# Three small attentions as one unrolled pipeline, with maxima subtracted in PSUM and outputs divided

**Profile.** The page is one execution under the profiler, slowest core; times in us unless marked ns, Lnnn a source line. Parts: engine busy times, 40 slices in busy tenths (PEclk is TensorE's granted clock), DMA queues, the critical chain, the costliest instruction groups (busy, mean ns, idle before and its releaser), DMA issues. The chain is left out here.

```text
span 3149.7 us, 75554 instructions
## 1 busy us (share of the span) xinstructions
PE 2430.9 (77%) x28887; PEld 1699.9 (54%) x28887; DVE 2401.5 (76%) x5003; ACT 1600.5 (51%) x2708; POOL 1622.0 (51%) x1350
## 2 busy tenths in 40 slices
PE   3555546766665787869994899999697799999789
PEld 2444444544444555647772566666464466666545
DVE  5999987999995999965775888788343788888544
ACT  3554545544442666636772555555442455555444
POOL 3545535544442666645773766666211666666422
PEclk9887778888885998879996999999898999999989
DMA  3000001000000000000000000000010000000021
GB/s 103 12 10 10 8 1 31 17 10 15 11 1 11 15 14 10 8 8 18 22 12 18 1 2 0 0 0 1 22 31 27 1 2 0 0 0 1 9 57 50
DMA packets 64753, 44.87 MB, mean 14 GB/s; under 512 B 43936, under 2 KB 53280, under 8 KB 64416
## 3 DMA queue, kind: packets, MB, share of 16 engines
q1 hardware_dynamic: 64544, 42.00, 4.8%
HBM read 29.47 MB, written 4.19 MB: 11 GB/s over the span
## 5 line engine op out<-in xcount | busy, mean ns | idle before, releaser
L569 POOL TENSOR_TENSOR A_pr<-A_pr,A_rec 128x2048 f32<-128x2048 f32 x96 | 347.5, 3620 | 548.1 <-DVE A_rec L723 548.1
L863 PE MATMUL PS<-ident,A_pr 128*128 128x128 f32 x1536 | 281.0, 344 | 230.9 <-POOL A_pr L569 212.6
L863 PEld LDWEIGHTS PS<-ident,A_pr 128*128 128x128 f32 x1536 | 237.2, 181 | 247.2 <-POOL A_pr L569 227.7
L815 ACT ACTIVATE A_pr<-A_pr 128x2048 f32<-128x2048 f32 x96 | 183.6, 1912 | 325.2 <-DVE A_pr L680 324.6
L1584 POOL TENSOR_TENSOR wa_qk<-wa_qk,wa_y 128x1024 f32<-128x1024 f32 x128 | 243.8, 1904 | 162.2 <-DVE wa_y L1612 162.2
L1589 POOL TENSOR_TENSOR wa_qk<-wa_qk,wa_tb 128x1024 f32<-128x1024 f32 x128 | 302.3, 2362 | 48.0 <-DVE wa_tb L1660 47.6
L1763 PE MATMUL PS<-wa_wqkv,hT 128*128 128x512 f32 x512 | 264.2, 641 | 69.8 <-ACT hT L1707 35.6
L1573 POOL TENSOR_TENSOR h<-h,wa_rden 128x512 f32<-128x512 f32 x128 | 133.7, 1044 | 223.0 <-DVE wa_rden L1646 222.9
L678 DVE TENSOR_REDUCE A_mx<-PS 128x32 f32<-128x2048 f32 x96 | 216.7, 2257 | 32.8 <-PE PS L916 32.2
L721 DVE TENSOR_REDUCE A_sums<-A_pr 128x32 f32<-128x2048 f32 x96 | 218.4, 2275 | 6.0 <-ACT A_pr L815 5.8
L680 DVE TENSOR_TENSOR A_pr<-PS,A_mx 128x2048 f32<-128x2048 f32 x96 | 220.0, 2292 | 3.3
(11 more groups left out here) (272 smaller groups left out, 6179.1 us busy)
## 6 DMA issues: line engine op xcount, KB each, us to landing
A_cg<-ctx_t SPq DMA_DIRECT2D x48, 256.0 KB, 2.7
dl_cg<-ctx_t SPq DMA_DIRECT2D x16, 256.0 KB, 2.7
gf_hs<-Y SPq DMA_DIRECT2D x32, 128.0 KB
y_rows<-gf_xo SPq DMA_DIRECT2D x16, 256.0 KB, 2.3
gf_hs<-Y SPq DMA_DIRECT2D x64, 63.0 KB
A_mraw<-mask_batch SPq DMA_DIRECT2D x16, 128.0 KB, 2.2
early<-weights SPq DMA_DIRECT2D x1, 1860.0 KB, 18.9
wa_wqkv<-weights SPq DMA_DIRECT2D x2, 768.0 KB, 4.2
```

The source lines that it names most:

```text
L569: nc.gpsimd.tensor_tensor(q, q, rec[n % 2][:, :].unsqueeze(2).to_broadcast([P, 32, SEQ]), ALU.mult).then_inc(sa["pn"], 1)
L815: nc.scalar.activation(pr[n % 2][:, :], pr[n % 2][:, :], ACT.Exp, scale=score_scale).then_inc(sa["exp"], 1)
L863: op = nc.tensor.transpose(PTP[:, c * P:(c + 1) * P], pr[k % 2][:, :].rearrange("p (r t m c) -> p r t m c", r=Q4, t=2, m=2)[:, pair // 2, ...
```

**Starting point.**

| what | value |
|---|---|
| time, median of 3 (lowest, highest) | 3150.67 us (3148.21, 3151.62) |
| the profiled execution: time, span | 3151.51 us, 3149.7 us |
| mean granted TensorE clock | 0.898 |
| TensorE busy | 2430.9 us (77%) |
| VectorE busy | 2401.5 us (76%) |
| ScalarE busy | 1600.5 us (51%) |
| GpSimd busy | 1622.0 us (51%) |
| last operation of the third small attention begins | 1399.85 us |

**Reference program.**

```python
h = layernorm(x)
q, k, v = h @ Wq, ctx @ Wk, ctx @ Wv       # layer 0: no projections
s = (q . k per head) * scale               # masked in layers 1 and 2
x = x + softmax(s) @ v @ Wo + bo
h = layernorm(x)
# layer 0: x += int8-quantised h @ int8 weights, scales put back
# layer 1: x += (h @ We + be) * gate, for tokens that fit an expert's capacity (8 experts)
# layer 2: x += h filtered by a sparse spectrum, as one 128x128 matrix, + bias
```

**Modification.** The three stages become one pipeline over 48 groups, fully unrolled. Steps of neighbouring groups are interleaved in a fixed order on each engine; a group is now four units of 128x1024 scores (two PSUM banks each, two pairs in turn). What a unit does:

- Masks are multiplied in from transposed mask rows against an identity of 64 rows; then come the scores, with `start` and `stop` so that more can be added.
- VectorE takes the negated maxima from PSUM (128x16) and splits them into two bf16 parts. TensorE transposes these (64 rows), ScalarE copies them, and TensorE adds them to the scores in PSUM by a product with a matrix of ones and zeros (`expand`).
- ScalarE's exponential reads PSUM and writes SBUF. The probabilities are not divided. They are transposed and copied in 128x1024 pieces through one pair of banks.
- The values carry a column of ones per head, so the product gives outputs (64 queries x 18 columns) and sums together. VectorE takes reciprocals of the sums and multiplies 128x256 outputs. The outputs are transposed, copied and projected; the sum with `X` reads PSUM directly.
- The feed-forward result is read from PSUM by VectorE; biases of layers 1 and 2 are added by products; the second normalisation is done on ScalarE. `Y` serves as room for probabilities; weights are loaded in another order; masks come transposed from the host.

```diff
-                                nc.vector.tensor_tensor(R, S, mx[:, :].unsqueeze(2).to_broadcast([P, 32, SEQ]),
-                                                        ALU.subtract).then_inc(sa["sub"], 1)
...
-                                nc.vector.tensor_reduce(sums[:, :], R, op=ALU.add, axis=AX).then_inc(sa["sum"], 1)
...
-                                nc.gpsimd.tensor_tensor(q, q, rec[n % 2][:, :].unsqueeze(2).to_broadcast([P, 32, SEQ]),
-                                                        ALU.mult).then_inc(sa["pn"], 1)
...
+                        def maxima(u, g):
+                            after(dve, f"S{u}", g)
+                            nc.vector.tensor_reduce(nmx[u][:, :, :].rearrange("p r n -> p (r n)"),
+                                                    SC[u % 2].rearrange("p (n k) -> p n k", k=SEQ), op=ALU.max, axis=AX,
+                                                    negate=True).then_inc(at[f"mx{u}"], 1)
...
+                            nc.vector.tensor_copy(sp_[u][:, :, 0:8], nmx[u][:, :, :]).then_inc(at[f"hi{u}"], 1)
+                            after(dve, f"hi{u}", g)
+                            nc.vector.tensor_tensor(sp_[u][:, :, 8:16], nmx[u][:, :, :], sp_[u][:, :, 0:8], ALU.subtract
+                                                    ).then_inc(at[f"sp{u}"], 1)
...
+                            nc.vector.reciprocal(rec[h_][:, :, :], attended(h_)[:, :, 16:18]).then_inc(at[f"rc{h_}"], 1)
...
+                        def exponentials(u, g):
+                            after(act, f"nA{u}", g)
+                            after(act, f"PT{u}", g - 1)
+                            nc.scalar.activation(pr[u], SC[u % 2], ACT.Exp, scale=SCALES[kind(g)]).then_inc(at[f"ex{u}"], 1)
...
+                            for r in range(2):
+                                m = slice(32 * r, 32 * r + 16)
+                                op = nc.tensor.matmul(bank[:, r, :].rearrange("p (n k) -> p n k", k=SEQ), nT[u][m, :], expand[m, :, :],
+                                                      start=False, stop=True, skip_group_check=True)
+                            op.then_inc(at[f"nA{u}"], 1)
...
+                                            op = nc.tensor.matmul(
+                                                out_[SEQ * b:SEQ * (b + 1), t, pair, :],
+                                                pT[u][:, r, t, m, SEQ * b:SEQ * (b + 1)],
+                                                vb[g % 2][:, 4 * h_ + 2 * t + b, pair, :], start=True, stop=True)
...
         stages = [
-            lambda: small_attention("A0", False, False, 1.0 / math.sqrt(SMALL_DIM), 0, int8=True),
-            lambda: small_attention("A1", True, False, 1.0 / math.sqrt(D), 1, routed=True),
-            lambda: small_attention("A2", True, True, 1.0 / math.sqrt(SMALL_DIM), 2, spectral=True),
+            small_attentions,
             decoder_layer]
```

More of the change, by code:

```diff
@@ new lines, in small_attentions, with live, after, after_last @@
+        def small_attentions():
+            TOTAL = 3 * GROUPS
+            KINDS = ("A0", "A1", "A2")
+            SCALES = (1.0 / math.sqrt(SMALL_DIM), 1.0 / math.sqrt(D), 1.0 / math.sqrt(SMALL_DIM))
+            UNITS = range(4)
+            HALF = range(2)
+            E = EXPERTS
+            everywhere = ["bn1", "ag1", "ve1", "rs1", "nm1", "HT", "HTc", "kb", "bn2", "ag2", "ve2", "rs2", "nb2", "nm2", "T2",
+                          "T2c", "FO", "FX"]
+            for u in UNITS:
+                everywhere += [f"{n}{u}" for n in ("S", "mx", "hi", "sp", "nT", "nTc", "nA", "ex", "PT", "PTc", "AV")]
+            for h_ in HALF:
+                everywhere += [f"{n}{h_}" for n in ("V", "vb", "rc", "ml", "oT", "oTc", "OU", "xb", "X")]
+            spans = {n: (0, TOTAL) for n in everywhere}
+            spans.update({n: (GROUPS, TOTAL) for n in ("Q", "Qc", "K", "Kc")})
+            spans.update({n: (0, GROUPS) for n in ("am", "sc", "qrec", "rnd", "clip", "qn", "FXa")})
+            spans.update({n: (GROUPS, 2 * GROUPS) for n in ("mk", "lg", "lgc", "lm", "ch1", "exq", "eq", "tm", "ch2", "ct", "ctc",
+                                                            "den", "gate", "pos", "run", "keep", "kp", "ad")})
+            at = {n: sem("sa_" + n) for n in spans}
+            sa_cg = [sem(f"sa_context{l}") for l in range(LANES)]
+            sa_mk = [sem(f"sa_mask{l}") for l in range(LANES)]
+            def live(g, name="S0"):
+                return spans[name][0] <= g < spans[name][1]
+            def after(eng, name, g):
+                if live(g, name):
+                    eng.wait_ge(at[name], g - spans[name][0] + 1)
+            def after_last(eng, g, readers):
+                for name, lag in readers:
+                    if live(g - lag, name):
+                        after(eng, name, g - lag)
+                        return
+            def kind(g):
+                return g // GROUPS
+            def rows(t, g, a=0, n=T):
+                first = T * (g % GROUPS) + a
+                return t[:, first:first + n, :]
+            def row(t, g, k):
+                return t[:, T * (g % GROUPS) + k, :]
+            def by_tile(ap):
+                return ap.rearrange("p (t c) -> p t c", t=T)
@@ L391, in small_attention @@
             with ExitStack() as c:
                 def sb(n, shape, dt=F32):
[L393 to L397, removed]
+                    return c.enter_context(nc.sbuf_tensor(f"sa_{n}", shape, dt))
@@ new lines, in small_attentions, with _ @@
+                run = sb("run", [P, E])
+                lm, den, gate, tm, kp, cf = (sb(n, [P, T]) for n in ("lm", "den", "gate", "tm", "kp", "cf"))
+                pre = {n: sem("sa_pre_" + n) for n in ("mask", "dve", "pe", "zero")}
+                with nc.Block() as block:
+                    @block.sync
+                    def _(sp):
+                        for b in range(2):
+                            sp.dma_start(mall_raw[SEQ * b:SEQ * (b + 1), :], mask2T).then_inc(pre["mask"], 16)
+                        sp.wait_ge(pre["mask"], 32)
@@ new lines, in _, with context_loaded, weights_loaded, rows_are_final @@
+                        sp.wait_ge(rest_loaded, 16)
+                    def context_loaded(eng, g):
+                        eng.wait_ge(sa_cg[g % 2], 16 * (g // 2 + 1))
+                    def weights_loaded(eng, g):
+                        if g == GROUPS:
+                            eng.wait_ge(rest_loaded, 16)
+                    def rows_are_final(eng, g):
+                        if g == 0:
+                            eng.wait_ge(x_loaded[0], 16)
+                        elif g == T:
+                            eng.wait_ge(x_loaded[1], 16)
+                        after(eng, "FXa", g - GROUPS)
+                        if kind(g) == 2:
+                            after(eng, "FX", g - GROUPS)
@@ new lines, in rs1, with rs2, make_kb @@
+                        def rs1(g):
+                            inverse_root(1, g, g % 2)
+                        def rs2(g):
+                            inverse_root(2, g, 2 + g % 2)
+                        def make_kb(g):
+                            for u in UNITS:
+                                after(pool, f"S{u}", g - 2)
+                            if kind(g):
+                                after(pool, "Kc", g)
+                                src = kT[g % 2]
+                            else:
+                                context_loaded(pool, g)
+                                src = cg[g % 2]
+                            for j in range(Q4):
+                                op = nc.gpsimd.tensor_scalar(
+                                    kb[g % 2][:, :, j, :], src[:, :].rearrange("p (b k) -> p b k", b=NB),
+                                    bk[kind(g)], w["head_cols"][:, j:j + 1], ALU.add, ALU.mult)
+                            op.then_inc(at["kb"], 1)
@@ new lines, in make_xb, with make_FXa @@
+                        def make_xb(h_, g):
+                            rows_are_final(pool, g)
+                            weights_loaded(pool, g)
+                            after(pool, f"X{h_}", g - 1)
+                            bo = (w["A0_bo"], w["A1_bo"], bo2[:, :])[kind(g)]
+                            nc.gpsimd.tensor_tensor(xb[h_][:, :, :], rows(X, g, 2 * h_, 2), all_tiles(bo, 2), ALU.add
+                                                    ).then_inc(at[f"xb{h_}"], 1)
+                        def make_FXa(g):
+                            after(pool, "FX", g)
+                            nc.gpsimd.tensor_tensor(rows(X, g), rows(X, g), tmp[:, :, :], ALU.add).then_inc(at["FXa"], 1)
@@ new lines, in moments, with bn1, ag1 @@
+                        def moments(k, g, a):
+                            after(dve, f"bn{k}", g)
+                            for t in range(T):
+                                op = nc.vector.bn_aggr(mv[a][:, t, :], st[a][:, t, :])
+                            op.then_inc(at[f"ag{k}"], 1)
+                        def bn1(g):
```

(126 more changed lines are left out.)

1142 lines of the change are left out of this document (532 added, 610 removed), and 9 rows, old and new, of the table start.

**Estimate beforehand.** TensorE was to become the limit: 48 groups at 21.5 us take 1032 us, plus 30 for filling and draining, said to be 313 us less than before. Forecast 2835 us, between 2720 and 2950 us.

**Outcome.** The kernel now needs 10.0% less time.

| | before | after |
|---|---|---|
| time, median (lowest, highest), us | 3150.73 (3148.21, 3151.62) | 2834.32 (2830.11, 2838.16) |
| ratio, 95% interval | | 0.8997 [0.8981, 0.9012] |
| span of the profiled execution, us | 3149.7 | 2836.4 |
| mean granted TensorE clock | 0.898 | 0.969 |
| TensorE busy, us | 2430.9 (77%) | 2550.1 (90%) |

By the medians the kernel takes 316.4 us less. The two profiled executions differ by 313.3 us, and before the next stage begins 314.2 us are gone (1401.7 less 1087.5), so the rest of the span is the same to 1 us.

The account below looks back on a forecast made before the run.

Parts of the forecast that it names:

- VectorE's full passes over the scores: Small attentions: two of three go, subtraction (2.29 us a half group) and sum (2.27 us), about 9.1 us a group.
- 28.5 us a group: Kernel before, three small attentions: their 48 groups were taken at roughly this pace each, seams included.
- term of 30 us for filling and draining: Pipeline's ends: 30 us added for filling and draining once instead of three times.
- 18 us of work a group in the first attention and 21 to 22 in the others: TensorE after the change: estimated work a group, making it the limiting engine.
- 21.5 us a group: Small attentions after the change: expected pace with some waiting, 1032 us for 48 groups.
- 1750 us left untouched: Rest of the kernel after the three stages, which end at about 1400 us: taken as unchanged.
- VectorE was put at 18 to 19 us a group: First attention: VectorE's remaining work with maxima, small splits, output divisions and PSUM operands; less in the others.
- ScalarE was put at 16: Small attentions: ScalarE still exponentiates and copies transposed probabilities, some 16 us a group.
- TensorE's terms: Small attentions: from 14.5 to 20 us a group, less value transposes and half the mask product, plus maxima and output work.
- The division on GpSimd: Small attentions: division of all probabilities (3.62 us a half) goes, and with it the chain softmax, division, transposition.
- The way to the other side: Small attentions: maxima hand-offs stall the in-order engines, 29.5 us a group, kernel near 3190 us; slower given 0.05.
- chain of 14 us: Small attentions: probability transposes' one PSUM pair, shared with five other products, about 14 us, below the limit but tight.

**Why the prediction came out right.**

**The main cause.** In the kernel before, VectorE's full passes over the scores set the pace. The change takes two of the three away, and VectorE's work in the small attentions fell from 1217 to 746 us. Two kernels show the cause from both sides. The kernel before, with nothing but the sum over its probabilities left out, took 2966.6 us in place of 3150.2, 184 us less, 58 to 64 us in each of the three attentions. And with sums over 128x1024 numbers put back on VectorE, eight a group and read by nobody, the changed kernel took 3077.8 us in place of 2834.3: 243 of the 316 us were lost again, though a part of this is TensorE's clock (below).

**The second cause is the seams.** By VectorE's maxima, of the 314 us 184 come from the first two attentions, 128 from the two seams between attentions (63.0 and 78.3 us before, 6.0 and 7.2 now) and 12 from the end of the last; the third attention became 9 us longer. The prediction had the seams only inside its 28.5 us a group and in a term of 30 us for filling and draining. When the changed pipeline was cut into three, it took 90 us more by its ratio (0.9282, interval 0.9238 to 0.9325), with 34 and 38 us more at the two seams. What made the seams of the kernel before longer still was not run.

**Which engine limits next.** The prediction said TensorE, with 18 us of work a group in the first attention and 21 to 22 in the others. In the second and third TensorE is busy for nearly the whole of 23.0 and 22.1 us a group. That this is a limit of throughput is shown by two kernels. With all the work kept but the waits on the maxima's way cut, the time stayed (2829.1 us, ratio 0.8972 with the interval 0.8947 to 0.8997, against 0.8997 with 0.8981 to 0.9012). With the transposition, copy and subtraction of the maxima left out, 2.5 us of TensorE's work a group, it fell to 2776.9 us, by 2.2 and 1.9 us a group in the second and third attention. In the first attention the busy time came to 18.0 us a group as forecast (266.05 us for 14.75 groups), but taking TensorE's work away gained nothing there. With VectorE busy for 219 of the 240 us from 80 to 320 us and TensorE for 230, both are near their limit, and which one sets the pace stays open.

In the third attention nothing was gained: it took 338.9 us before and 347.9 now. TensorE's busy time there rose from 270 to 345 us, so its added work now fills the stretch, while the kernel before with the sum alone left out needed 279.8 us for it.

The Trainium skill, "Perfetto Trace Analysis", section "Identifying the Most-Contended Engine", warns that the busy time of matrix products does not tell how near TensorE is to its peak rate, and names in its place the share of peak arithmetic reached and the weight loads' busy share. Here the loads were busy for 188 of 260 us in the second attention and the products for 259. For the other question, whether TensorE sets the pace, the products' busy share gave the right sign: taking work away brought back nearly its busy time. The share of peak arithmetic was not worked out here.

**The sum.** It had 21.5 us a group, 48 groups, and 30 us for filling and draining, which make 1062 us, and from this it came to 313 us less. Measured were 21.4 us a group on average (19.0, 23.0, 22.1) and 316 us less. The agreement is partly luck:
- The sum does not close. 1062 us and the 1750 us left untouched make 2812, not 2835; 313 us less needs stages that end at 1375 us before, and they ended at 1401.7.
- Filling and draining was put too low by about the same amount: the new stage ended at 1087.5 us, which is 61 us more than 48 groups of 21.4. The two slips nearly cancel.
- VectorE was put at 18 to 19 us a group in the first attention. It has 15.8 (232.86 us for 14.75 groups). ScalarE was put at 16 and has 13.6 there.
- The clock was left out. TensorE's terms were taken from rows at a granted clock of 0.81 to 0.86; in the changed kernel it is 0.99. From 40 to 320 us a transposition of probabilities took 388 ns on average before and 293 now. So TensorE's added work was larger than the estimate in busy time shows, and the higher clock paid for a part of it. Its old work was also read a little low: counted by VectorE's maxima it was 14.5, 21.0 and 18.8 us a group, not 14.5 to 20.

**The clock is a part of the gain.** With the sums put back on VectorE, TensorE issued 2492 products in 280 us in place of 3742 and was busy nearly as long (258 against 266 us), at a granted clock of 0.70 in place of 1.00, a mixture of its two levels of 1.2 and 2.4 GHz. The Trainium skill, "TensorE: Matmul & The Clock Gate", section "HAM oscillation — how this bites in real kernels", describes pauses that bring the slow clock, so that the work after them runs slow. The trace agrees in direction: TensorE stood idle for 22 of 280 us with the sums and for 14 without. No single pause was tied to a fall of the clock, and the last section has a stretch that does not fit. In the kernel without the transposition, copy and subtraction of the maxima the clock may have worked against the saving: in the first attention, which gained nothing, TensorE was busy for 176 of 200 us at a clock of 0.89 in place of 193 at 1.00.

**The division on GpSimd** was counted as gone with no price of its own. It had one: in the kernel before, with the sum already left out, dropping the division too saved another 90 us (2966.6 to 2876.7). 60 us of this came in the second attention, not because TensorE waited for the division (1.9 us in 308) but because VectorE's own small operations ran beside it: a subtraction of 128x32 numbers took 2988 ns in the median and 191 without the division, and VectorE's work in that attention fell from 364.2 to 302.4 us at the same number of instructions. In the first attention, where TensorE's transpositions had waited 79.9 us in 400, it gave 22 us.

**The parts do not add.** 184 us for the sum, 90 for the division and 90 for the seams already come to more than 316, without the pass of subtraction. They were found in different kernels, and the added work on TensorE takes some back, as the third attention shows. How much the subtraction alone was worth was not run.

**The way to the other side** was that the hand-offs of the maxima between VectorE, TensorE and ScalarE would stall the engines. Cutting the waits gained 5 us, within the spread. That the one pair of PSUM banks for probabilities and five other products makes a chain of 14 us was an estimate; no run tested it.

**What to carry to other kernels.**

When an engine's full passes set the pace, count what each pass costs and look for another engine that can do it as a by-product of work it does anyway: here a column of ones in a product that is needed, and a small product added in PSUM, replaced two passes of 2.3 us a half group. Before such a change add up the next engine's work for each stage by itself, since the gain ends there: here the third attention became 9 us longer. Count the seams between stages too; here they held 128 us. When a large operation on GpSimd goes, look also at VectorE's small operations that ran beside it. Then read the granted clock of the stretch and the mean durations: from 40 to 320 us TensorE's transpositions of probabilities took 388 ns on average in the kernel before, 293 in the changed one and 399 with the sums put back, at granted clocks of 0.81, 1.00 and 0.70.

**What was not expected of the hardware.**

TensorE ran slow for a stretch in which the profile's granted clock says 1.00. This is so at the start of the changed kernel itself, from 40 to 80 us, and over at 120 to 160 us (after the bar: busy us, mean ns of one product):

```profile
40.00:80.00 40.00, 36.19 (x302) 22.47 (x294) 13.94 (x38) 15.91 (x29) 6.45 (x11) 1.00 0.05 14
L970 PE MATMUL PS<-sa_kb,hT 32*64 32x256 f32 x108 | 13.4, 641 | 0.0
L1009 PE MATMUL PS<-ident,Y 128*128 128x128 f32 x40 | 9.8, 428 | 0.0
```

```profile
120.00:160.00 40.00, 38.45 (x566) 27.95 (x558) 36.77 (x118) 31.66 (x63) 15.13 (x22) 1.00 0.05 15
L970 PE MATMUL PS<-sa_kb,hT 32*64 32x256 f32 x144 | 9.8, 387 | 0.0
L1009 PE MATMUL PS<-ident,Y 128*128 128x128 f32 x64 | 8.6, 278 | 0.0
```

The same instructions took 641 and 387 ns. So the 1.00 of the first attention hides a slow beginning, and its 19.0 us a group holds it: from 80 to 320 us a group took 18.1 us (53 maxima in 240 us). The kernel with the waits cut shows the same until about 120 us (593 ns from 80 to 120, granted 1.00).

In the profiled, longest execution of the kernel cut into three the slow beginning lasted until about 160 us (641 ns from 100 to 160). A second one came from 320 to 360 us, again 641 ns, this time with a granted clock of 0.50, although TensorE was busy for all of these 40 us. Why the record shows the full clock in the first case, and why the clock stayed low under full work in the second, stays open. Read the durations of the products beside the granted clock.
